# A new order for the opening of a language-model tower: normalisation, powers of A and the additions of D

## The edit

In GpSimd's stream the inverse deviation of tile 0 stands behind three of tile 1's gathers in place of two, gathers run two tiles ahead in place of three (tile 3's follow tile 1's inverse deviation), and D is added four tiles behind in place of eight. In TensorE's stream the opening's products have a new order: the products for A^4 and A^8 and their transposes stand between the projections of tile 1, and the transpose of A^8 is taken in the last pair. The copies of these powers out of PSUM go from VectorE to ScalarE. VectorE takes tile 0's statistics in two portions around two of the low parts of the weights.

```diff
@@ -50,7 +50,7 @@
 STRIDES = (1, 2, 4, 8)
 HALF = BATCH * OUTER
 FF_PARTS = 6
-D_LAG = 8
+D_LAG = 4
 HI, LO = 0, 1
 SCALE = 1.0 / 127.0
 EPS = 1e-5
@@ -309,9 +309,9 @@
                 pool.tensor_tensor(rstd[:, :], var_eps[:, :], neg_half[:, :], ALU.pow).then_inc(rstd_set, 1)
 
             gather(0, first_rows)
-            gather(1, [gathered[1]] * GROUPS, 0, 2)
+            gather(1, [gathered[1]] * GROUPS, 0, 3)
             rstd_of(0)
-            gather(1, [gathered[1]] * GROUPS, 2, 4)
+            gather(1, [gathered[1]] * GROUPS, 3, 4)
             pool.sem_inc(rows_in, 1)
             gather(2, [gathered[0]] * GROUPS)
 
@@ -322,10 +322,10 @@
                 if j + 1 < STEPS:
                     pool.wait_ge(gathered[(j + 1) % 2], ((j + 2) // 2) * GROUPS * 16)
                     pool.sem_inc(rows_in, 1)
-                if j + 3 == STEPS - 3:
+                if j + 2 == STEPS - 3:
                     pool.wait_ge(fflo_set, 2)
-                if j + 3 < STEPS:
-                    gather(j + 3, [gathered[(j + 1) % 2]] * GROUPS)
+                if 0 < j < STEPS - 2:
+                    gather(j + 2, [gathered[j % 2]] * GROUPS)
 
             def add_d(j):
 
@@ -426,8 +426,6 @@
                 pe.wait_ge(vlo_set, 4 * i + 2)
                 if inside(i, 1, PAIRS):
                     pe.wait_ge(slo_set, 2 * i)
-                else:
-                    pe.wait_ge(pow_set, 8)
                 for m in range(KD):
                     product(st_ps[:, m, :], abt, m, vT, last=False)
 
@@ -456,13 +454,24 @@
             def even_step(i):
                 ug(2 * i + 1, 0)
                 if not inside(i, 1, PAIRS):
-                    power_plain(3, st_ps[:, 1])
-                if inside(i, 0, PAIRS - 1):
-                    transposes(2 * i + 2)
-                ug(2 * i + 1, 1)
+                    power(2, st_ps[:, 1])
+                    ug(1, 1)
+                    pe.wait_ge(mixlo_set, 3)
+                    power_plain(2, st_ps[:, 0])
+                    transposes(2)
+                    pe.wait_ge(act_set, 3)
+                    power(3, up_ps[:, 0])
+                else:
+                    if inside(i, 0, PAIRS - 1):
+                        transposes(2 * i + 2)
+                    else:
+                        power_plain(3, xt_ps[:, 0])
+                    ug(2 * i + 1, 1)
                 even_states(i)
 
             def odd_step(i):
+                if not inside(i, 1, PAIRS):
+                    pe.wait_ge(pow_set, 7)
                 if inside(i, 0, PAIRS - 1):
                     ug(2 * i + 2, 0)
                 outputs(i)
@@ -485,24 +494,20 @@
                     odd_states(i)
 
             power(0, st_ps[:, 0])
+            pe.wait_ge(ident_set, 1)
+            power_plain(0, st_ps[:, 1])
             pe.wait_ge(ld_mix, 32)
             small(up_ps[:, 2, :], raw[:, 6], raw[:, 0]).then_inc(mix_done, 1)
-            pe.wait_ge(ident_set, 1)
-            power_plain(0, st_ps[:, 1])
+            power(1, st_ps[:, 0])
+            transposes(0)
             small(up_ps[:, 3, :], raw[:, 6], raw[:, 5]).then_inc(mix_done, 1)
-            transposes(0)
-            power(1, st_ps[:, 0])
             pe.wait_ge(wlo_set, 2)
             ug(0, 0)
-            power_plain(1, st_ps[:, 1])
             pe.wait_ge(mixlo_set, 2)
             ug(0, 1)
-            power(2, st_ps[:, 0])
             transposes(1)
-            power_plain(2, st_ps[:, 1])
-            power(3, st_ps[:, 0])
-            small(st_ps[:, 1, :], raw[:, 1], raw[:, 5]).then_inc(mix_done, 1)
-            pe.wait_ge(mixlo_set, 3)
+            power_plain(1, st_ps[:, 1])
+            small(st_ps[:, 0, :], raw[:, 1], raw[:, 5]).then_inc(mix_done, 1)
             even_step(0)
             odd_step(0)
             with pe.Fori(1, PAIRS - 1) as i:
@@ -652,12 +657,21 @@
             act.wait_ge(ld_ug, 32)
             w_hi(wut, raw[:, 2])
             w_hi(wgt, raw[:, 3])
+
+            def power_out(r, side, ps):
+
+                act.wait_ge(pow_done, 2 * r + side + 1)
+                act.activation(powers_of_a[r + 1][side], ps.rearrange("p (k n) -> p k n", k=KD),
+                               ACT.Copy).then_inc(pow_set, 1)
+
+            power_out(0, 0, st_ps[:, 0])
             act.wait_ge(ld_mix, 32)
             w_hi(ct, raw[:, 5])
+            power_out(0, 1, st_ps[:, 1])
+            act.wait_ge(pow_set, 1)
+            w_hi(a2t, powers_of_a[1][0])
             act.wait_ge(ld_w, 16)
             w_hi(bt, raw[:, 4])
-            act.wait_ge(pow_set, 1)
-            w_hi(a2t, powers_of_a[1][0])
 
             def mix_hi(n, dst, ps):
 
@@ -665,7 +679,7 @@
                 act.activation(dst[:, HI], ps.rearrange("p (k n) -> p k n", k=KD), ACT.Copy).then_inc(mixhi_set, 1)
 
             mix_hi(0, abt, up_ps[:, 2])
-            mix_hi(1, cbt, up_ps[:, 3])
+            power_out(1, 0, st_ps[:, 0])
 
             def x_hi(n):
 
@@ -708,10 +722,19 @@
 
             def even_step(i):
                 gates(2 * i + 1, 0)
-                if inside(i, 0, PAIRS - 1):
-                    act.wait_ge(ug_done, 4 * i + 4)
-                    x_hi(2 * i + 2)
-                gates(2 * i + 1, 1)
+                if not inside(i, 1, PAIRS):
+                    power_out(2, 0, st_ps[:, 1])
+                    power_out(2, 1, st_ps[:, 0])
+                    x_hi(2)
+                    gates(1, 1)
+                    power_out(3, 0, up_ps[:, 0])
+                else:
+                    if inside(i, 0, PAIRS - 1):
+                        act.wait_ge(ug_done, 4 * i + 4)
+                        x_hi(2 * i + 2)
+                    else:
+                        power_out(3, 1, xt_ps[:, 0])
+                    gates(2 * i + 1, 1)
 
             def odd_step(i):
                 if inside(i, 0, PAIRS - 1):
@@ -730,12 +753,15 @@
                     s_hi(i)
 
             x_hi(0)
+            mix_hi(1, cbt, up_ps[:, 3])
             act.wait_ge(bias_set, 1)
             gates(0, 0)
+            act.wait_ge(ug_done, 2)
+            x_hi(1)
             gates(0, 1)
-            x_hi(1)
+            power_out(1, 1, st_ps[:, 1])
+            mix_hi(2, cat, st_ps[:, 0])
             v_hi(0, False, 0)
-            mix_hi(2, cat, st_ps[:, 1])
 
             def ff_hi(dst, src, semaphore, count):
 
@@ -836,14 +862,18 @@
 
             def norm_stats(n):
 
-                if not (isinstance(n, int) and n == 0):
+                if isinstance(n, int) and n == 1:
+                    dve.wait_ge(gathered[1], GROUPS * 16)
+                else:
                     wait_alone(dve, rows_in, n + 1)
                 for g in range(GROUPS):
-                    if isinstance(n, int) and n == 0:
-                        dve.wait_ge(first_rows[g], 16)
                     last = dve.bn_stats(bn[:, g, :], hres[:, n * GROUPS + g, :])
                 last.then_inc(bn_set, 1)
                 mean_variance(n)
+
+            def first_stats(g):
+                dve.wait_ge(first_rows[g], 16)
+                return dve.bn_stats(bn[:, g, :], hres[:, g, :])
 
             def norm_apply(n, first_row):
 
@@ -891,8 +921,6 @@
                                          op0=ALU.mult, op1=ALU.add).then_inc(added, 1)
 
             def even_step(i):
-                if not inside(i, 1, PAIRS):
-                    power_out(3, 1, st_ps[:, 1])
                 gate(2 * i + 1, 0)
                 if inside(i, 0, PAIRS - 1):
                     x_lo(2 * i + 2)
@@ -935,34 +963,31 @@
                 dve.wait_ge(pow_done, 2 * r + side + 1)
                 dve.tensor_copy(powers_of_a[r + 1][side], ps.rearrange("p (k n) -> p k n", k=KD)).then_inc(pow_set, 1)
 
+            first_stats(0)
+            first_stats(1)
             w_lo(1, wut, raw[:, 2])
             w_lo(2, wgt, raw[:, 3])
-            power_out(0, 0, st_ps[:, 0])
+            first_stats(2)
+            first_stats(3).then_inc(bn_set, 1)
+            mean_variance(0)
             w_lo(3, ct, raw[:, 5])
-            norm_stats(0)
-            norm_apply(0, 0)
-            power_out(0, 1, st_ps[:, 1])
-            w_lo(4, bt, raw[:, 4])
-            mix_lo(0, abt, up_ps[:, 2])
-            mix_lo(1, cbt, up_ps[:, 3])
             dve.wait_ge(ld_small, 48)
             dve.tensor_scalar(bias[:, 1, :], bias[:, 1, :], 0.5, None, ALU.mult).then_inc(bias_set, 1)
+            norm_apply(0, 0)
+            w_lo(4, a2t, powers_of_a[1][0])
             x_lo(0)
-            power_out(1, 0, st_ps[:, 0])
+            mix_lo(0, abt, up_ps[:, 2])
             norm_stats(1)
-            w_lo(5, a2t, powers_of_a[1][0])
-            power_out(1, 1, st_ps[:, 1])
+            mix_lo(1, cbt, up_ps[:, 3])
             norm_apply(1, 1)
             gate(0, 0)
-            power_out(2, 0, st_ps[:, 0])
+            w_lo(5, bt, raw[:, 4])
+            x_lo(1)
             norm_stats(2)
-            power_out(2, 1, st_ps[:, 1])
             gate(0, 1)
-            x_lo(1)
+            mix_lo(2, cat, st_ps[:, 0])
```

(2 more changed lines are left out.)

## What the kernel has to compute

```python
h = W.T[x]                                   # x: 16 x 512 tokens, rows of 256
n = (h - mean(h)) / sqrt(var(h) + 1e-5)
u = gelu(n @ W_u.T + b_u) * sigmoid(n @ W_g.T + b_g)
s_t = s_{t-1} @ A.T + u_t @ Bm.T             # recurrence over time, s_0 = 0
h = h + (s_t @ Cm.T + D)
n2 = layernorm(h)
wg, wu, wd = w_gate / 127, w_up / 127, w_down / 127     # int32 weights, hidden size 768
out = h + (silu(n2 @ wg.T) * (n2 @ wu.T)) @ wd.T
```

## Baseline

| | |
|---|---|
| time, median of 3 runs | 615.93 us (615.34 to 616.63) |
| profiled execution: time, span | 614.81 us, 613.0 us |
| TensorE matmuls busy | 583.7 us (95%) |
| TensorE weight loads busy | 505.8 us (83%) |
| VectorE busy | 423.6 us (69%) |
| ScalarE busy | 238.4 us (39%) |
| GpSimd busy | 165.8 us (27%) |

### Its profile

One profiled execution on the slowest core, in us unless ns is written; L12 is line 12 of the kernel. 1 busy time (PEld: TensorE's weight loads), 2 busy tenths in 40 slices (PEclk: granted clock), 3 DMA queues, 4 the chain that ended last, 5 costly groups with the idle time before them and its releaser, 6 DMA issues.

```text
span 613.0 us, 9735 instructions
## 1 busy us (share of the span) xinstructions
PE 583.7 (95%) x3288; PEld 505.8 (83%) x3288; DVE 423.6 (69%) x875; ACT 238.4 (39%) x415; POOL 165.8 (27%) x200
## 2 busy tenths in 40 slices
PE   6789999999999998699999999999999999999996
PEld 4668788888887787589889889988988998998885
DVE  3665776786788943576776777777777777777753
ACT  3224554654454421133433433442443343334342
POOL 5753365677833962100000000000000000000000
PEclk9979999999999999889999999999999999999999
DMA  5361221221200001010010010010020010010001
GB/s 182 86 208 49 71 84 41 83 68 41 96 8 26 35 0 69 1 35 1 34 70 0 34 68 29 6 68 34 0 68 34 0 68 34 11 57 34 34 17 56
DMA packets 11764, 29.78 MB, mean 49 GB/s; under 512 B 2400, under 2 KB 5088, under 8 KB 11744
## 3 DMA queue, kind: packets, MB, share of 16 engines
q1 hardware_dynamic: 8672, 21.14, 9.5%
q0 software_dynamic: 3072, 8.39, 4.6%
HBM read 16.94 MB, written 12.58 MB: 48 GB/s over the span
## 4 chain that ended last, share of the span: by engine, by line
PE 87%; DVE 5%; POOL 2%; issue 2%; ACT 1%; DVEq 0%; DMA 0%; ACTq 0%; POOLq 0%
PE up_ps L574 29%; PE st_ps L589 15%; PE up_ps L363 11%; PE xt_ps L384 10%; PE st_ps L363 9%; PE xt_ps L373 4%; PE xt_ps L363 3%; DVE xn L854 1%; POOL hres L299 1%; PE st_ps L523 1%; PE up_ps L393 1%; DVE vT L875 1%; PE st_ps L393 1%; PE st_ps L384 1%; POOL rstd L309 1%
## 5 line engine op out<-in xcount | busy, mean ns | idle before, releaser
L574 PE MATMUL up_ps<-xT,w_ff 128*128 128x512 f32 x768 | 191.3, 393 | 0.0
L574 PEld LDWEIGHTS up_ps<-xT,w_ff 128*128 128x128 f32 x768 | 138.9, 188 | 25.8
L786 ACT ACTIVATE work<-up_ps 128x512 f32<-128x512 f32 x96 | 57.6, 600 | 177.1 <-PE up_ps L574 177.1
L1054 DVE TENSOR_TENSOR work<-up_ps,work 128x512 f32<-128x512 f32 x96 | 66.2, 689 | 70.5 <-ACT work L786 70.5
L307 POOL TENSOR_SCALAR var_eps<-mv 128x4 f32<-128x4 f32 x32 | 7.5, 234 | 364.2 <-DVE mv L834 357.3
L589 PEld LDWEIGHTS st_ps<-w_ff,hT 128*128 128x128 f32 x768 | 98.0, 188 | 4.1
L589 PE MATMUL st_ps<-w_ff,hT 128*128 128x256 f32 x768 | 100.6, 280 | 0.0
L363 PE MATMUL up_ps<-xT,w 128*128 128x512 f32 x384 | 95.7, 398 | 3.2 <-DVE xT L861 1.7
L363 PEld LDWEIGHTS up_ps<-xT,w 128*128 128x128 f32 x384 | 71.0, 188 | 20.0 <-issue 2.5
L299 POOL DMA_INDIRECT hres<-table,idx x64 | 72.2, 1129 | 19.0 <-issue 17.8
L1046 DVE TENSOR_TENSOR hT<-work,hT 128x512 fp32r<-128x512 f32 x96 | 65.6, 684 | 2.1 <-ACT hT L793 0.6
(11 more groups left out here) (97 smaller groups left out, 584.7 us busy)
## 6 DMA issues: line engine op xcount, KB each, us to landing
out<-hres SPq DMA_DIRECT2D x16, 512.0 KB, 2.6
bv_dram<-bv SPq DMA_DIRECT2D x8, 512.0 KB, 2.6
s_in<-bv_dram SPq DMA_DIRECT2D x8, 512.0 KB, 4.0
hres<-table,idx POOLq DMA_INDIRECT x64, 2.9
hres<-w_gate SPq DMA_DIRECT2D x1, 768.0 KB, 4.5
hres<-w_up SPq DMA_DIRECT2D x1, 768.0 KB, 7.4
raw<-w_down SPq DMA_DIRECT2D x1, 768.0 KB, 8.2
raw<-a_t SPq DMA_DIRECT2D x1, 256.0 KB, 2.7
```

What stands on the lines that cost most here:

```text
L574: mm = pe.matmul(up_ps[:, 2 * (m % 2) + side, :], w_gu[:, ws, k, c:c + P], xT[:, rs, k, :], start=n == 0, stop=n == KD * len(parts) - 1)
L786: act.activation(silu[:, m % 2, :], up_ps[:, 2 * (m % 2), :], ACT.Silu, scale=SCALE).then_inc(silu_set, 1)
L1054: dve.tensor_tensor(hid[:, m % 2, :], up_ps[:, 2 * (m % 2) + 1, :], silu[:, m % 2, :], ALU.mult).then_inc(hid_set, 1)
```

## Forecast, written ahead of the run

TensorE, busy 95% of the span, was taken as the bound. Idleness 5.1, slow clock 1.9 and statistics 0.9 us sum to 7.9, less 0.5 for new waits: from 615.93 to 608.5 us, range 605.5 to 612.0.

## Timing with the edit

The kernel now needs 0.99% less time.

| | before | changed |
|---|---|---|
| time, median of 5 runs | 615.93 us (613.55 to 616.92) | 609.43 us (608.35 to 610.70) |
| ratio, 95% interval | | 0.9901 (0.9874 to 0.9928) |
| profiled execution: time, span | 614.81 us, 613.0 us | 609.38 us, 607.6 us |

What follows compares the result with a forecast made beforehand.

Steps and rivals of the forecast that it cites:

- 5.1 us of TensorE's idleness in the opening: Opening: TensorE's idle 2.0 and 2.0 us of 20 to 40 us, plus 1.1 us awaiting the mixing matrix, can go.
- 1.9 us of slow clock: Opening: the product of powers at 33.91 us took 3.78 us against 1.90 at 14.17; the 1.9 us difference can go.
- 0.9 us for tile 0's statistics taken by group: Opening: statistics by group bring the first projection forward by some 0.9 us, limited by cold products ahead of it.
- 0.5 us back for new waits: Of the 7.9 us sum, 0.5 us is left for waits of the new order.
- the inverse deviation of tile 1 was late: Opening: statistics ready at 22.2 us, inverse deviation begun at 27.72 behind ten gathers; behind five it comes near 22.7 us.
- the opening's loss hung on this one thing: Opening: the loss hangs on tile 1's inverse deviation, begun at 27.72 us though its mean and variance were ready at 22.2.
- the cold products: Opening: products ahead of the first projection, said to limit its advance to some 0.9 us.
- later nothing should change: After the opening: no change expected, since TensorE's longest wait between 64 and 225 us was 0.8 us.
- the strongest way to the other side: D's additions delay inverse deviations and slow VectorE: 1 us for eleven tiles, 2 us in opening; 621 us, slower chance 0.06.
- the transpose moved to the last pair: Opening to last pair: the transpose of A^16 is only moved, 0.6 us here or there.

Runs made afterwards that it cites:

- the second profile: The changed kernel run again with no edit, against the kernel before: 609.01 us, ratio 0.9902.

## Afterwards

### Why the prediction was right, and where it was not

Forecast were 608.5 us, with a range of 605.5 to 612.0; measured were 609.43 us against 615.93 before. The forecast took off 5.1 us of TensorE's idleness in the opening, 1.9 us of slow clock and 0.9 us for tile 0's statistics taken by group, and put 0.5 us back for new waits. The direction and the size were right. That the total came so close is in part luck, because two errors cancel: the opening gave more than was forecast, and 2.8 us that were not forecast went elsewhere.

**The main cause: TensorE no longer runs dry in the opening, and two causes share that about equally.** The first product of states (TensorE's first multiplication into the recurrence) moved from 48.11 to 39.66 us, 8.5 us. The gathers two tiles ahead in place of three, put alone into the kernel before, brought that product to 43.53 us and the kernel to 610.69 us (ratio 0.9937). The changed kernel with only the gathers three tiles ahead again reached it at 43.42 us and took 613.76 us. So each half alone is worth 4.6 to 4.7 us of the opening.

**Right: the inverse deviation of tile 1 was late.** The forecast put it at 22.7 us instead of 27.7, and it started at 22.70 us. With it went TensorE's wait of 2.4 us for the normalised rows, and the granted clock of 30 to 40 us rose from 0.66 to 1.00, so that the slow product of powers (A^16) fell from 3.78 to 1.97 us; with the gathers' lead alone changed the clock was 1.00 too, and the product took 1.99 us. (From 34 to 38 us the kernel before had 0.50, the lower of the two levels, 1.2 GHz; 1.00 is the upper, 2.4 GHz.) The forecast read that term off this one product, as 1.9 us (it was 1.8), and so too small as a whole: behind the same wait the transpose of A^8 took 1.11 us where it now takes 0.60, and a mixing product 2.19 where it now takes 1.89.

**Wrong in its attribution: that the opening's loss hung on this one thing.** With only the inverse deviation mended, TensorE still waited 1.71 us for VectorE's copy of the transpose of A^8 and 1.79 us for the mixing matrix. In the changed kernel both waits are gone: a projection stands between A^8 and its transpose, the transposes of tile 2's rows stand between that and A^16, and the mixing matrix is awaited only after tile 1's second projection. The idleness that the forecast added up (2.0 + 2.0 + 1.1 us) was the right total, so the sum held although its first sentence did not. Which engine copies the powers had no part in it, for the four copies that were tried: with them back on VectorE the stretch from the first projection to the first product of states stayed at 19.2 us (23.7 us with the gathers' lead alone). That TensorE's order carries this half is what these runs leave; the order was not run by itself.

**Wrong: 0.9 us for the statistics by group.** The first projection started at 20.49 and 19.69 us in two profiles of the changed kernel, and at 19.96 us before. The second group's rows are there only at 10.3 to 10.8 us, and two low parts of weights then stand ahead of the third and fourth group. With the statistics in one piece again it started at 19.53 us. What holds it now is not the cold products (those ahead of it at the slow rate), as forecast, but the normalised rows of tile 0: TensorE waited 2.7 us for them. In three further profiles, each with one other thing changed, the wait was only 0.3 to 1.4 us, behind a mixing product that ran slow (3.1 to 3.6 us), but the transposes of these rows still started at 16.2 to 17.0 us and the projection 2.8 us later. In the first profile the granted clock after that idle time was 0.54 for 16 to 19 us, which lengthened the transposes to 1.97 and a mixing product to 2.59 us, where the second profile has 1.09 and 1.89; in the second it stayed at 1.00. From the first projection on, though, 8.98 us were won, more than the 7.0 us that the sum had for idleness and slow clock: 8.98 = 28.15 - 19.17 us of that stretch. Of this 0.6 us is the transpose of A^16, which left the opening, and 0.8 us the two further slow operations named above.

**Wrong: "later nothing should change".** The forecast took TensorE's small waits before, at most 0.8 us between 64 and 225 us, as proof of slack, and took GpSimd's load per tile (10 us of 12) to fit. It left out when the additions run. Four tiles behind, in the third and fifth pair of tiles, they start 0.04 us ahead of VectorE's gate operation (it multiplies the two halves of the gated projection), which then takes 3.32 us instead of 0.69, and TensorE waited 1.39 us at 106.5 and 1.72 us at 156.6 us for the low part of xT behind it. With D eight tiles behind and all else as changed both waits were gone, the stretch from the first product of states to the chunks' starts fell from 190.1 to 187.35 us, and the kernel took 606.27 us against 609.01. This was named as the strongest way to the other side, but sized at 1 us for each of eleven tiles; two tiles paid, 2.8 us in all. Of that way's two parts only the slowing of VectorE came: at 105.3 us GpSimd had sat idle for 2.5 us ahead of the inverse deviation, so the additions did not push it back there. The Trainium skill, page "SBUF — State Buffer", section "SBUF: two separate sides", has the exclusion of VectorE operations with two SBUF inputs by GpSimd operations that read SBUF as a rule, and the trace agrees with its 3.32 us.

**Right: the transpose moved to the last pair is 0.6 us here or there.** It took 0.60 us in the opening and takes 0.60 us in the last pair. With a wait for normalised rows near 184 us that grew from 0.38 to 0.74 us it makes up the last 1.0 us that is given back (187.35 against 186.35 us). That wait goes with the lead of the gathers: it was 0.66 us with them two ahead in the kernel before, and 0.38 us with them three ahead in the changed kernel.

Added up on the profiles: 8.5 us won by the first product of states, 2.8 us lost to the additions of D, 1.0 us to the moved transpose and that wait, leaves 4.7 us at the chunks' starts, as measured (234.46 against 229.75 us). The rest of the span's 5.4 us, 0.7 us, arose behind that mark, where the program is the same, and is scatter: that stretch took 376.8 to 378.9 us in the eight profiles (378.5 before, 377.9 changed). Single runs of the changed kernel differ by up to 3.4 us.

The third and fifth pair of tiles pay because the additions begin just ahead of a gate operation there, which then waits for all four. In the second and fourth pair a gate operation was already running when the first addition began; the two engines took turns, the two gate operations took 2.2 us together, and TensorE didn't wait. What decides the 0.04 us stays open. It was not tried whether D four tiles behind costs the same with gathers three ahead in the kernel before; with the other changes and gathers three ahead the waits were there too, 1.40 and 1.72 us.

### What to carry to other kernels

Look in each engine's own order for a short operation on the critical path that stands behind queued work which nobody needs yet: here four gathers too many ahead of one inverse deviation cost 4.6 us of the opening. In the stream of the bottleneck put independent work between an operation and whatever needs its copied result; which engine does the copy made no difference here for four copies. Before work on GpSimd is moved into a steady phase, check not only that it fits the period but which VectorE operations that read SBUF it will meet, and which of the two will start first. Work that fits on average can still land just ahead of the one operation that others wait for.

### What the runs showed of the hardware

- Four additions on GpSimd (2.81 us together) held one VectorE operation with two SBUF operands for 3.32 us (0.69 alone), when the first addition began 0.04 us ahead of it: it did not get in between them, though each is an instruction of its own. Where a like operation was running as the additions began, the next one got in behind the first addition (1.18 us, additions 1.27 and 1.18). Two VectorE operations with one operand in PSUM took 1.29 us together inside such additions, as they do elsewhere.
- Operations with one tensor operand in SBUF are not all spared: beside additions at 180.5 to 184.0 us of the changed kernel VectorE's four normalising operations (`xn<-hres,mv,rstd`) took 2.64 us, where they took 1.47 us at 33.0 us with no addition near. By which mechanism was not tested.
- The clock after idleness of TensorE is not the same from run to run: behind 2.7 us of waiting in the opening the granted clock of 16 to 19 us was 0.54 in one profile of the changed kernel and 1.00 in another, with the same instructions and a wait of nearly the same length (2.71 and 2.65 us). With the gathers three ahead it was 0.80 behind a wait of 3.14 us.
